# 7x7 window attention on one core: a new order of a unit's work on all engines, with the value product, variance and y one step later

## What was changed

TensorE's order in a step was scores, pj, transposes (t), cz, v, var, o, y, q, k. It becomes scores, v, o, var, t, y, k, pj, q, cz. The value product is now of unit u-2 (was u-1), and var and y are of unit u-3 (were u-2); projection, z and cz stay with unit u-2. ScalarE's order was probs_t, squares, v copies, exp, logarithm and rstd, att, q, k; it becomes v copies, att, logarithm and rstd, probs_t, exp, k, q, squares. VectorE's z moves from before the scores to after the probabilities, followed by y, low k and low q. The PSUM banks are dealt anew, and the result's store and GpSimd's output step follow one unit later. No operation is added or removed. In the diff, "..." stands for lines left out; blocks that moved unchanged are shown once.

```diff
--- before.py
+++ after.py
 TURN_STEPS = [1, 2, 3, 4, 6, 9, 10, 12, 14, 17, 18, 19, 20, 21, 24, 26, 27, 31]
-BLOCK_TURNS = [("pj", 0, -2, 0), ("t", 0, -1, 2), ("t", 1, -1, 3), ("cz", 0, -2, 1), ("v", 0, UPS, 0),
-               ("var", 0, -2, 1), ("o", 0, -1, 2), ("y", 0, -2, 3), ("q", 0, UPS, 0), ("k", 0, UPS, 1)]
+BLOCK_TURNS = [("v", 0, UPS, 0), ("o", 0, -2, 1), ("var", 0, -3, 0), ("t", 0, -1, 2), ("t", 1, -1, 3),
+               ("y", 0, -3, 1), ("k", 0, UPS, 0), ("pj", 0, -2, 2), ("q", 0, UPS, 3), ("cz", 0, -2, 2)]
 GRID_PER = {kind: 2 for kind in KINDS}
 BLOCK_PER = {kind: 2 if kind == "t" else 1 for kind in KINDS}
 
...
-                    if i == 1 and there(s - 1, NSTRIP):
+                    if i == 2 and there(s - 1, NSTRIP):
 
                         sp.wait_ge(unit_done, s * UPS)
                         sp.dma_start(net_flat[:, bass.ds((s - 1) * STRIP, STRIP)],
...
-                    if there(done, NU):
-                        t.wait_ge(taken["o"], u - 1)
-                        enter("pj", u)
-                        t.matmul(m_ps[:, bank["pj"], 0:UT], proj_t[:, :], att[:, b, :],
-                                 start=True, stop=True).then_inc(made["pj"], 1)
+                    if there(s + 1, NSTRIP):
+                        if i == 0:
+                            t.wait_ge(normed, s + 2)
+                        enter("v", u)
+                        for n in range(WPU):
+                            col = (i * WPU + n) * BT
...
+                                to = m_ps[PAD * odd:PAD * (odd + 1), bank["v"], n * 64:(n + 1) * 64]
+                                mm = t.matmul(to.rearrange("p (a d) -> p a d", a=2),
+                                              xn[:, 1 - p, col:col + PAD], wv, start=True, stop=True)
+                        mm.then_inc(made["v"], 1)
+                    if there(u - 2, NU):
+
+                        t.wait_ge(taken["t"], 2 * (u - 1))
+                        q = (i - 2) % UPS
+                        pv = p if i >= 2 else 1 - p
+                        t.wait_ge(taken["v"], u - 1)
+                        enter("o", u)
+                        for n in range(WPU):
...
+                                mm = t.matmul(m_ps[64 * a:64 * (a + 1), bank["o"], n * BT:(n + 1) * BT],
+                                              vals[:, pv, q, at:at + 64],
...
+                        mm.then_inc(made["o"], 1)
+                    if there(u - 3, NU):
+                        t.wait_ge(taken["cz"], u - 2)
+                        enter("var", u)
+                        t.matmul(m_ps[:, bank["var"], 0:UT], c["mean_w"][:, :], sq[:, :],
+                                 start=True, stop=True).then_inc(made["var"], 1)
                     if there(u - 1, NU):
 
                         t.wait_ge(probs_made, u)
...
-                    if there(done, NU):
+                    if there(u - 3, NU):
+                        enter("y", u)
+                        t.matmul(m_ps[:, bank["y"], 0:UT], mlp_t[:, :], z[:, 1 - b, :],
+                                 start=True, stop=True).then_inc(made["y"], 1)
+                    if there(s + 1, NSTRIP):
+                        enter("k", u)
+                        t.matmul(m_ps[:, bank["k"], 0:UT], qkv_t[:, P:2 * P], xn[:, 1 - p, i * UT:(i + 1) * UT],
+                                 start=True, stop=True).then_inc(made["k"], 1)
+                    if there(u - 2, NU):
+                        t.wait_ge(taken["o"], u - 1)
+                        enter("pj", u)
+                        t.matmul(m_ps[:, bank["pj"], 0:UT], proj_t[:, :], att[:, b, :],
+                                 start=True, stop=True).then_inc(made["pj"], 1)
+                    if there(s + 1, NSTRIP):
+                        enter("q", u)
+                        t.matmul(m_ps[:, bank["q"], 0:UT], qkv_t[:, 0:P], xn[:, 1 - p, i * UT:(i + 1) * UT],
+                                 start=True, stop=True).then_inc(made["q"], 1)
+                    if there(u - 2, NU):
                         t.wait_ge(taken["pj"], u - 1)
                         enter("cz", u)
                         t.matmul(m_ps[:, bank["cz"], 0:UT], c["center"][:, :], z[:, b, :],
                                  start=True, stop=True).then_inc(made["cz"], 1)
-                    if there(s + 1, NSTRIP):
...
-                    if there(done, NU):
-                        t.wait_ge(taken["cz"], u - 1)
...
-                    if there(u - 1, NU):
...
-                    if there(done, NU):
...
-                    if there(s + 1, NSTRIP):
...
-                    if there(s + 1, NSTRIP):
...
+                    if there(s + 1, NSTRIP):
+                        a.wait_ge(made["v"], u + UPS + 1)
...
+                        a.activation(v5[0:64, :, 0, :], m4[0:64], ACT.Copy)
+                        a.activation(v5[64:128, :, 1, :], m4[64:128], ACT.Copy).then_inc(taken["v"], 1)
+                    if there(u - 2, NU):
+                        a.wait_ge(made["o"], u - 1)
...
+                        a.activation(att[:, b, :], m_ps[:, bank["o"], 0:UT], ACT.Copy).then_inc(taken["o"], 1)
+                    if there(u - 3, NU):
+                        a.wait_ge(made["var"], u - 2)
+                        a.activation(lnv[:, :], m_ps[:, bank["var"], 0:UT], ACT.Ln,
...
+                        a.activation(rstd[:, :], lnv[:, :], ACT.Exp, scale=-0.5).then_inc(rstd_made, 1)
                     if there(u - 1, NU):
                         for k in range(2):
                             a.wait_ge(made["t"], (u - 1) * 2 + k + 1)
...
                             a.activation(probs_t[:, 1 - b, 4 * k:4 * k + 4, :], m_ps[:, bank["t"] + k, :],
                                          ACT.Copy).then_inc(taken["t"], 1)
+                    if there(u, NU):
+                        a.wait_ge(shift_done, u + 1)
...
+                        a.activation(expd[:, :, :], shifted[:, :, :], ACT.Exp).then_inc(exp_done, 1)
+                    if there(s + 1, NSTRIP):
+                        high("k", 2, s, i, u)
+                    if there(s + 1, NSTRIP):
+                        high("q", 0, s, i, u)
                     if there(u - 2, NU):
                         a.wait_ge(made["cz"], u - 1)
...
                         a.activation(sq[:, :], m_ps[:, bank["cz"], 0:UT], ACT.Square).then_inc(taken["cz"], 1)
-                    if there(s + 1, NSTRIP):
...
-                    if there(u, NU):
...
-                    if there(u - 2, NU):
...
-                    if there(u - 1, NU):
...
-                    if there(s + 1, NSTRIP):
-                        high("q", 0, s, i, u)
-                    if there(s + 1, NSTRIP):
-                        high("k", 2, s, i, u)
...
-                    v.wait_ge(made["k"], (s - 1) * UPS)
+                    v.wait_ge(made["q"], (s - 1) * UPS)
...
-                    if there(u - 2, NU):
...
-                        v.tensor_tensor(z[:, b, :], m_ps[:, bank["pj"], 0:UT],
-                                        res[:, pr, q * UT:(q + 1) * UT], ALU.add).then_inc(taken["pj"], 1)
                     if there(u, NU):
...
                                         ALU.mult).then_inc(probs_made, 1)
+                    if there(u - 2, NU):
+
+                        v.wait_ge(made["pj"], u - 1)
...
+                        v.tensor_tensor(z[:, b, :], m_ps[:, bank["pj"], 0:UT],
+                                        res[:, pr, q * UT:(q + 1) * UT], ALU.add).then_inc(taken["pj"], 1)
+                    if there(u - 3, NU):
+                        v.wait_ge(made["y"], u - 2)
+                        v.wait_ge(rstd_made, u - 2)
...
+                        v.tensor_tensor(y[:, 1 - b, :], m_ps[:, bank["y"], 0:UT], rstd[:, :],
+                                        ALU.mult).then_inc(taken["y"], 1)
                     if there(s + 1, NSTRIP):
-                        low("q", 0, i, u)
-                    if there(u - 2, NU):
...
+                        low("k", 2, i, u)
                     if i == UPS - 1 and there(s + 2, NSTRIP):
                         norm_strip(s + 2, p)
                     if there(s + 1, NSTRIP):
-                        low("k", 2, i, u)
+                        low("q", 0, i, u)
...
-                    if there(u - 2, NU):
-
...
-                        if i == 2 and positive(s - 1):
+                    if there(u - 3, NU):
...
+                        q = (i - 3) % UPS
+                        pd = p if i >= 3 else 1 - p
+                        if i == 3 and positive(s - 1):
                             g.wait_ge(stored[p], 16 * sh)
-                        g.wait_ge(taken["y"], u - 1)
+                        g.wait_ge(taken["y"], u - 2)
```

More of the change, by code:

```diff
@@ L533, in body @@
                     b = i % 2
-                    done, half = u - 2, i // 2
+                    half = i // 2
                     if there(u, NU):
@@ L581, in body @@
                         mm.then_inc(made["v"], 1)
-                    if there(done, NU):
```

(95 more changed lines are left out.)

## What the kernel has to compute

```python
def mha(x, qkv_w, proj_w, proj_b, rel_table, rel_idx):     # per window: N = 49 tokens, D = 128, 4 heads
    qkv = (x @ qkv_w.T).reshape(B, N, 3, NUM_HEAD, hd).transpose(2, 0, 3, 1, 4)
    q, k, v = (qkv[0], qkv[1], qkv[2])
    attn = jnp.einsum('bhnd,bhmd->bhnm', q, k) * hd ** 0.5
    attn = jax.nn.softmax(attn + bias[None], axis=-1)
    out = jnp.einsum('bhnm,bhmd->bhnd', attn, v).transpose(0, 2, 1, 3).reshape(B, N, D)
    return out @ proj_w.T + proj_b

def tblock(x, ...):
    net = mha(x, ...) + x
    net = layernorm(net, ln_g, ln_b)
    shortcut = net
    net = net @ fc1_w.T + fc1_b
    net = net @ fc2_w.T + fc2_b
    return net + shortcut
```

## The kernel as it stood

| what | value |
|---|---|
| time, median of three | 5498.41 us |
| span of the profiled execution | 5497.5 us |
| busy share over the span: TensorE, VectorE, ScalarE | 92%, 79%, 74% |
| busy in 600 to 1000 us of the span: TensorE, VectorE, ScalarE | 357.71, 323.15, 252.21 us |
| granted TensorE clock in 600 to 1000 us | 1.00 |
| units completed in 600 to 1000 us (between 42 and 43 of each operation) | about 42.5 |
| mean of one z, y, low half (VectorE) | 566, 556, 558 ns |
| mean of one reciprocal, probs (VectorE) | 253, 978 ns |
| one score group of 32 matmuls, first to last (TensorE) | 0.70 us |
| mean of one copy of v out of PSUM (ScalarE, two per unit), of att | 592, 479 ns |

### Profiler output for the unedited kernel

The page is one execution under the profiler, slowest core; times in us unless marked ns, Lnnn a source line. Parts: engine busy times, 40 slices in busy tenths (PEclk is TensorE's granted clock), DMA queues, the critical chain, the costliest instruction groups (busy, mean ns, idle before and its releaser), DMA issues. The chain is left out here.

```text
span 5497.5 us, 131212 instructions
## 1 busy us (share of the span) xinstructions
PE 5032.1 (92%) x46382; PEld 3088.9 (56%) x46382; DVE 4340.5 (79%) x6776; ACT 4068.0 (74%) x6972; POOL 817.3 (15%) x447
## 2 busy tenths in 40 slices
PE   3898888988899999999999999999999999999963
PEld 1555555555456555555555555556555555555642
DVE  5787878877688888888888888888888888888843
ACT  0566666665688888888888888888888888888864
POOL 1232332323011111111111111011111111111100
PEclk9999999999899999999999999999999999999986
DMA  6554455544111111111111111111111111111148
GB/s 218 124 131 125 125 130 129 133 124 104 50 44 45 37 40 46 40 42 40 46 40 41 40 46 34 43 43 47 34 41 45 43 39 40 46 41 41 36 204 363
DMA packets 213743, 423.40 MB, mean 77 GB/s; under 512 B 58800, under 2 KB 126896, under 8 KB 210352
## 3 DMA queue, kind: packets, MB, share of 16 engines
q1 hardware_dynamic: 195632, 359.84, 23.8%
q10 hardware_dynamic: 16400, 28.38, 1.4%
q0 software_dynamic: 1008, 25.69, 1.1%
HBM read 131.14 MB, written 77.07 MB: 38 GB/s over the span
## 5 line engine op out<-in xcount | busy, mean ns | idle before, releaser
L1132 DVE CUSTOM_DVE_ANT_0 g_score<-g_s_ps,gbias 128x1024 f32<-128x1024 f32 x1568 | 1920.5, 1225 | 510.4 <-PE g_s_ps L982 398.4
L1085 ACT ACTIVATE g_probs<-g_score,row_min 128x1024 f32<-128x1024 f32 x1568 | 1799.2, 1147 | 267.3 <-DVE row_min L1132 264.3
L966 PEld LDWEIGHTS g_t_ps<-ident,g_probs 128*128 128x128 f32 x12544 | 1456.4, 141 | 458.7 <-issue 317.3
L966 PE MATMUL g_t_ps<-ident,g_probs 128*128 128x128 f32 x12544 | 1632.9, 273 | 2.0 <-ACT g_probs_t L1076 1.3
L1144 DVE COPY g_probs_t<-g_t_ps 128x512 f32<-128x512 f32 x1568 | 1075.6, 686 | 111.7 <-PE g_t_ps L966 109.4
L1076 ACT ACTIVATE g_probs_t<-g_t_ps 128x512 f32<-128x512 f32 x1568 | 931.9, 594 | 258.4 <-PE g_t_ps L966 245.7
L982 PE MATMUL g_s_ps<-g_kstack,g_qstack 128*128 128x512 f16 x3136 | 954.1, 386 | 69.9 <-issue 59.5
L1007 PE MATMUL g_o_ps<-g_probs_t,g_vals 128*32 128x256 f32 x12544 | 1004.5, 392 | 4.9
L982 PEld LDWEIGHTS g_s_ps<-g_kstack,g_qstack 128*128 128x128 f16 x3136 | 178.9, 97 | 718.0 <-issue 601.0
L1169 POOL TENSOR_SCALAR inv_wide<-g_row_inv 128x512 f32<-128x512 f32 x98 | 146.5, 1495 | 1813.9 <-DVE g_row_inv L1154 1813.9
L1007 PEld LDWEIGHTS g_o_ps<-g_probs_t,g_vals 128*32 128x32 f32 x12544 | 249.3, 108 | 272.0 <-issue 270.0
(11 more groups left out here) (139 smaller groups left out, 5645.2 us busy)
## 6 DMA issues: line engine op xcount, KB each, us to landing
stack<-parts SPq DMA_DIRECT2D x1024, 98.0 KB
chunk<-in_x SPq DMA_DIRECT2D x49, 512.0 KB, 8.2
strip<-in_x SPq DMA_DIRECT2D x32, 784.0 KB, 4.2
net<-done_strip SPq DMA_DIRECT2D x32, 784.0 KB, 3.6
tokens<-net SPq DMA_DIRECT2D x49, 512.0 KB, 4.0
g_kstack<-g_kh SPq DMA_DIRECT2D x392, 64.0 KB, 2.0
g_kstack<-g_kl SPq DMA_DIRECT2D x392, 64.0 KB, 2.0
g_qstack<-g_qh SPq DMA_DIRECT2D x392, 64.0 KB, 2.0
```

Source lines behind the costliest of these rows:

```text
L966: mm = t.transpose(t_ps[:, k, m * P:(m + 1) * P], probs[:, b, at:at + P], c["ident"][:, :])
L1085: a.activation(probs[:, b, :], score[:, b, :], ACT.Exp, bias=row_min[:, b:b + 1], scale=-1.0, accum_out=row_sum[:, p, s:s + 1]).then_inc(e ...
L1132: v_.tensor_tensor_reduce(score[:, b, :], s_ps[:, b, :], c["gbias"][:, h, at:at + GW, :].rearrange("p r c -> p (r c)"), 1.0, 3.0e38, ALU.a ...
```

## Measured

The kernel now needs 6.5% more time.

| | before | after |
|---|---|---|
| time, median of four | 5495.5 us (5491.9 to 5498.8) | 5851.8 us (5842.3 to 5862.6) |
| span of the profiled execution | 5497.5 us | 5848.6 us |
| z of the first unit to z of the last (127 steps) | 171.7 to 1366.2: 1194.5 us | 179.5 to 1712.7: 1533.1 us |
| one step, mean | 9.41 us | 12.07 us |
| from the last z to the end | 4131.3 us | 4135.9 us |

The changed kernel takes 1.0647 times as long (95% interval 1.0630 to 1.0663), 356 us more. The steps of the first block hold 339 of the 351 us by which the two profiled spans differ.

The account below looks back on a forecast made before the run. VectorE closes the first block's loop before; after, a loop through VectorE, TensorE and ScalarE takes about 11.05 us against 9.4. For 128 units, 1.65 us each is about 210 us: 5705 us, between 5630 and 5760 8 times in 10.

Parts of the forecast that it names:

- The cause: First block: the exponential, issued later on ScalarE, closes a new loop through three engines, about 11.05 us against 9.4.
- The loop's length: First block, one z to the next: summed waits and operations of about 11.05 us, 1.65 us more for each unit.
- TensorE's clock taken as unchanged: First block: clock assumed unchanged though TensorE idles about 3 us per unit; a lowered clock lengthening the loop was a tail.
- The opposite way: TensorE sets the pace, four of six tile-shape switches go: 0.8 us per unit saved, about 5395 us; chance of faster 0.08.

## Afterwards

### Why the prediction was right in its mechanism and wrong in size

The forecast was 5705 us, between 5630 and 5760; the changed kernel took 5851.8 us.

**The cause: right.** The prediction held that the exponential, which ScalarE now issues behind the v copies, att, the logarithm, rstd and the probs_t copies, closes a loop through VectorE, TensorE and ScalarE: z, cz, scores, v, v copies, variance, logarithm, rstd, probs_t, exponential, row sum, probabilities, z. That is the main cause of the measured 356 us. With the exponential alone moved ahead of the logarithm the changed kernel took 5578.3 instead of 5851.8 us, and VectorE's wait before the row sum fell from 3.6 to 1.3 us per unit. With the exponential alone moved late in the kernel before, that one took 5620.2 instead of 5499.1 us.

**The loop's length: right, a little long.** Forecast was 11.05 us from one z to the next; at full clock the trace has 10.63 us. The terms fit one by one: z to cz 0.71 (forecast 0.6), cz to scores 0.82 (0.86), scores to v 0.54 (0.65), v to its copy 1.18 (1.2), the copies to the variance 1.25 (1.2), variance to logarithm 0.96 (1.0), logarithm, rstd and the two probs_t copies 2.0 (2.3), exponential to row sum 0.89 (0.9), row sum to z 2.27 (2.35). In the 114 of the 127 steps in which the engines' loop does not jump back, called ordinary here, this loop costs 1.48 us each, 168 us in all (10.66 us with TensorE kept busy, 9.18 before the change). The forecast was 1.65 us each, 210 us for all 128 units.

**The failed step: TensorE's clock taken as unchanged.** The prediction saw that TensorE would idle for some 3 us per unit and called a lowered clock a tail beyond the likeliest case. It was the ordinary case. TensorE stands 2.4 us for z in each unit, and the granted clock falls to 0.50 in 74 of the 114 ordinary steps. Most of the low stretch lies on scores, v and the value product, so on the TensorE part of the loop: v and the value product take 1.96 and 1.82 us in a unit at 0.50, where they take 1.13 and 1.09 at full clock. With q's product done four times per unit, which keeps TensorE busy while it would wait, the kernel took 5696.2 us and ordinary steps fell from 11.39 to 10.66 us, which prices the half clock there at 84 us.

The two levels seen here, 1.00 and 0.50, are 2.4 and 1.2 GHz. The Trainium skill, "TensorE: Matmul & The Clock Gate", section "HAM oscillation — how this bites in real kernels", describes a loop whose wait in every pass makes each pass start at the lower clock; the trace agrees in part (74 of 114 steps; 0.87 on the mean, 0.98 with the wait filled).

**The term left out: the jump of the loop.** The prediction multiplied one loop length by 128 and gave no price to the step in which the engines jump back in their rolled loop over two strips. Before, that step took 11.4 us, after 18.0: 13 times 6.7 us is 87 us. TensorE stops 2.9 us ahead of the scores (37.8 us in 13) and 2.0 us within v's products (26.4 us in 13) with no release by a semaphore, and half clock follows. Before, the first stop was there as well, 2.6 us, but only part of it reached VectorE: z waited 1.8 us for the projection behind it. Now scores and v both lie on the loop. With four strips in the loop's body, and so half the jumps, the long steps came 6 times instead of 13 and the first block was 41 us shorter. The 87 us are not the stops alone: with TensorE kept busy, where the second stop was missing too, the step took 15.0 us.

Loop 168, half clock 84 and jumps 87 us make the 339 us by which the steps of the first block grew. The two profiled spans differ by 351 us; of the other 12 us, 8 lie ahead of the first z and 4 to 5 behind the last, and were not followed up.

**The opposite way did not come.** The forecast's route to a faster kernel was that TensorE sets the pace and fewer switches of tile shape pay off. The switches do seem to cost: cz to the scores takes 0.82 us (cz to v took 0.86 before the change), while two like products follow each other in 0.66 us. By the Trainium skill, "TensorEngine Tiling (Array Packing)", section "Key Properties", a change of tiling mode drains TensorE; these numbers agree. But TensorE waits 2.4 us per unit for z, so what fewer switches save it elsewhere in the unit only lengthens that wait. Even with the exponential moved forward, ordinary steps were 9.26 us against 9.18 before. There the exponential waits for VectorE's shifted scores again (81.8 us in 101 units), as it did before the change.

### What to carry to other kernels

When an in-order engine serves several software-pipelined stages, follow each new order around the loop to itself: what matters is what stands in front of the one operation that another engine waits for, and moving that one operation was worth 274 of 353 us here. If the new loop leaves TensorE idle in every pass, price its part of the loop at half clock in the likeliest case, not in the tail. Price the pass in which a rolled loop jumps back by itself, since a stop that was hidden can come to lie on the path.

### What the runs showed of the hardware that was not expected

- With a wait of 2.4 us in every unit, TensorE's clock fell to 0.50 in 74 of the 114 ordinary steps. In the kernel before with the exponential moved late, it waited 1.8 us in most units and kept a mean of 0.99. A unit with the wait is not always followed by half clock (40 of the 114 steps ran at full clock throughout), so the price of one single wait can't be read from its length alone.
- The stops at a jump go with transfers of instructions. In the kernel before and in the changed one, in each of the 13 jumps of the first block, a transfer of 16 KB on the DMA queue "instruction" lands 1.6 to 1.8 us before the scores start. That it is this load that TensorE waits for is inferred from the times.
- The stop at a jump changed with code elsewhere. In the two kernels with longer code in the first block (three repeats of q's product, four strips in the loop's body) the second block, unchanged, was shorter: from the last z to the end 4102.4 and 4100.7 us, against 4135.9 in the changed kernel. Its own stops at the jump, ahead of the second block's scores, fell from 2.8 to 1.9 us each (waits of TensorE, 1800 to 5250 us: the changed kernel, then the one with q repeated):

```profile
PE g_s_ps L982 <- issue: 58.2, 21, 3.2
```

```profile
PE g_s_ps L984 <- issue: 42.2, 22, 2.2
```

The shorter stops are 16 of the 33 us between these two. In the other kernels, whose code is as long as before, the same stops took 2.7 to 2.8 us. That a different place of the code in memory is the reason was not tried. Whoever compares two kernels by their total time alone would have put these 33 to 35 us down to the edit.
